# First slot's second-layer attention and feed-forward run behind the last expert products, in a newly written order of steps

### Which function is being tuned?

```python
x = layernorm(x + attn0(x))    # 16 query heads of 8, 4 kv heads, causal, inner layernorm, output product
x = layernorm(x + experts(x))  # 4 of 8 experts can be chosen, top 2, H = 704:
#   h = silu(x @ w1[e]) * (x @ w3[e]);  y[e] = h @ w2[e];  sum of cw[e] * y[e]
x = layernorm(x + attn1(x))    # one head: Q, K = x Wq, x Wk of 64; causal softmax(Q K^T / 8) @ (x Wv)
def quantum(hidden, theta, w_real, w_imag):
    imag = w_imag * sin(theta + hidden * 0.1)
    return hidden + (cos(theta) * w_real + sin(theta) * w_imag) * imag * 0.1
x = layernorm(x + relu(quantum(x @ W1 + b1)) @ W2 + b2)   # W1 128x512, W2 512x128
# x: (4, 512, 128) float32
```

### Which lines change?

The first slot's `probs1`, `probs1_turn`, `probs1_out`, `attend1`, `residual3`, `x3_out`, `x3_turn` now stand behind the last `tanh_out`, `last_down` and `last_sum` on their engines; its `ffn_up` stands behind the second slot's `tail_peaks`, in two steps, and its `wrap`, `sine`, `activate` and `rectify` go around the second slot's `x3_out` and `x3T_out`. PSUM banks are dealt out anew, and `tail_masks` no longer waits for the first slot's activations. The lists of all four engines, their first parts too, are written anew. The computation itself is the same. The lists are cut here to where the first slot moves.

```diff
-X1_BANKS, X2_BANKS, Q1_BANKS, C1_BANKS = (1, 6), (1, 6, 2), (3, 7), (4, 7)
-V1_BANKS, S1_BANKS, T1_BANKS, H1_BANKS = (4, 6), (1, 0), (3, 1), ((3, 1), (2, 6))
+X1_BANKS, X2_BANKS, Q1_BANKS, C1_BANKS = (4, 6), (1, 6, 2), (3, 7), (4, 7)
+V1_BANKS, S1_BANKS, T1_BANKS, H1_BANKS = (4, 6), (1, 0), (3, 1), ((0, 2), (6, 6))
+P1_BANKS = (3, 1)
...
 PE_ORDER = """
...
-    down:26-27 up:33 x2_turn:0 down:28-29 up:34 queries1:0 masks1:0 up:35-36 scores1:0 down:30 up:37-38 values1:0
-    down:31-32 up:39 probs1_turn:0 down:33 y_turn:4 attend1:0 down:34-35 up:40 down:36 up:41-42 x3_turn:0 down:37-38
-    theta_turn:0 y_turn:5 down:39-41 up:43 y_turn:6 last_down:0-11 ffn_up:0 masks1:1 keep:2 x2_turn:1
-    keep:6 x2_turn:2 queries1:1 keep:4 queries1:2 values1:1 keep:2 scores1:1 tail_masks:0 keep:2 tail_scores:0-1 keep:1 tail_peaks:0 keep:7 attend1:1 tail_turns:0 rows_back:0 ffn_down:0 keep:4
-    x3_turn:1 keep:8 turns_up:0-1 ffn_up:1 rows_back:1 keep:9 ffn_down:1
+    up:28-29 y_turn:3 down:24 up:30 down:25 up:31 down:26 up:32 down:27-28 up:33-34 down:29 up:35 x2_turn:0 up:36
+    down:30 queries1:0 y_turn:4 masks1:0 up:37 down:31 up:38 down:32-35 values1:0 up:39 theta_turn:0 scores1:0 up:40
+    down:36-38 up:41 down:39-40 up:42 y_turn:5 down:41 last_down:0 up:43 last_down:1-3 y_turn:6 last_down:4-11
+    probs1_turn:0 keep:23 x2_turn:1 keep:1 attend1:0 x2_turn:2 masks1:1 queries1:1 keep:1 queries1:2 values1:1
+    scores1:1 x3_turn:0 tail_masks:0 tail_scores:0-1 keep:1 tail_peaks:0 ffn_up:0 keep:1 attend1:1 ffn_up:1
+    tail_turns:0 keep:12 x3_turn:1 keep:6 rows_back:1 rows_back:0 turns_up:0-1 ffn_up:2-3 ffn_down:0 keep:1 ffn_down:1
 """
 ACT_ORDER = """
...
-    tanh_out:33-34 yT_out:4 hidden_high:30-31 tanh_out:35 hidden_high:32 tanh_out:36-37 probs1:0 v1_out:0
-    hidden_high:33-34 tanh_out:38 yT_out:5 hidden_high:35 tanh_out:39-40 hidden_high:36-37 x3T_out:0 tanh_out:41
-    hidden_high:38 theta_out:0 tanh_out:42 yT_out:6 tanh_out:43 turn_weights:0 angle:0-1 x2T_out:1-2 sine:0-1 v1_out:1 rectify:0 load_exps:1 tail_probs:0-1
-    rectify:1 load_sines:1 x3T_out:1 tail_round:0 sine:2-3 rectify:2-3
+    tanh_out:36-37 hidden_high:34-35 yT_out:5 tanh_out:38 hidden_high:36 turn_weights:0 tanh_out:39 hidden_high:37
+    theta_out:0 v1_out:0 tanh_out:40 hidden_high:38 load_sines:0 tanh_out:41-42 yT_out:6 tanh_out:43 probs1:0
+    load_exps:1 x2T_out:1-2 x3T_out:0 v1_out:1 tail_probs:0-1 angle:0 load_sines:1 angle:1 sine:0 x3T_out:1 sine:1
+    rectify:0-1 tail_round:0 sine:2-3 rectify:2-3
 """
 DVE_ORDER = """
...
-    mixture:1 queries1_out:0 hidden:34-35 maxima1:0 hidden:36-37 angles:1 own_rows:0 tail_ones:0 probs1_out:0 residual3:0
-    hidden:38-39 x3_out:0 hidden:40 y_sum:4-5 hidden:41-42 hidden:43 y_sum:6 last_sum:0 x2_variance:1
-    last_sum:1 x2_variance:2 x2_out:1-2 wrap:0-1 queries1_out:1 activate:0-1 maxima1:1 tail_peaks_out:0 own_rows:1 residual3:1 x3_out:1 residual4:0 tail_wrap:0-1 activate:2-3 last_relu:0
-    y_out_rows:0 residual4:1 y_out_rows:1
+    queries1_out:0 hidden:35-36 mixture:1 y_sum:4 hidden:37-40 own_rows:0 hidden:41-42 y_sum:5 maxima1:0 hidden:43
+    y_sum:6 last_sum:0 x2_variance:1 last_sum:1 x2_variance:2 x2_out:1 probs1_out:0 x2_out:2 residual3:0 tail_ones:0
+    queries1_out:1 x3_out:0 maxima1:1 tail_peaks_out:0 own_rows:1 residual3:1 wrap:0 x3_out:1 wrap:1 activate:0-1
+    tail_wrap:0-1 activate:2-3 last_relu:0 residual4:0-1 y_out_rows:0-1
 """
 POOL_ORDER = """
...
-    x1_root:1 hidden_low:9-13 weight_parts:12 x1_root:2 hidden_low:14-25 x2_root:0 hidden_low:26-34 x3_root:0
-    hidden_low:35-36 x3_bias:0 hidden_low:37-38 x2_root:1-2 x3_root:1 x3_bias:1 y_root:0 y_root:1
+    hidden_low:15 weight_parts:11 hidden_low:16-18 weight_parts:12 hidden_low:19-25 x2_root:0 hidden_low:26-38
+    x2_root:1-2 x3_root:0-1 x3_bias:0-1 y_root:0-1
 """
...
             def tail_masks(_):
 
                 pe.wait_ge(dve_r3, 1)
-                pe.wait_ge(dve_act, NF)
...
-            def ffn_up(s):
+            def ffn_up(n):
+                s, pair = n // 2, n % 2
                 pe.wait_ge(act_x3T, s + 1)
-                for f in range(NF):
-                    last = mm(ps[:, H1_BANKS[s][f // 2], cols(f % 2)], f1[:, cols(f)], x3T[:, s, :], start=True, stop=True)
-                    if f % 2 == 1:
-                        last.then_inc(pe_h1, 1)
+                if n == 0:
+                    pe.wait_ge(dve_m1, SLOTS)
+                for f in (2 * pair, 2 * pair + 1):
+                    last = mm(ps[:, H1_BANKS[s][pair], h1_cols(s, f)], f1[:, cols(f)], x3T[:, s, :], start=True, stop=True)
+                last.then_inc(pe_h1, 1)
```

More of the change, by code:

```diff
@@ L153 @@
 PE_ORDER = """
[L154 to L168, removed]
@@ L169 @@
-    project:2 down:11 up:17-18 y_turn:1 down:12 up:19 x1_turn:1 down:13 up:20-21 down:14 x1_turn:2 down:15-17 up:22-24
-    down:18-20 gate:1 down:21-22 up:25 y_turn:2 up:26 down:23 up:27-29 y_turn:3 down:24 up:30-31 down:25 up:32
-    down:26-27 up:33 x2_turn:0 down:28-29 up:34 queries1:0 masks1:0 up:35-36 scores1:0 down:30 up:37-38 values1:0
-    down:31-32 up:39 probs1_turn:0 down:33 y_turn:4 attend1:0 down:34-35 up:40 down:36 up:41-42 x3_turn:0 down:37-38
-    theta_turn:0 y_turn:5 down:39-41 up:43 y_turn:6 last_down:0-11 ffn_up:0 masks1:1 keep:2 x2_turn:1
@@ L174 @@
-    keep:6 x2_turn:2 queries1:1 keep:4 queries1:2 values1:1 keep:2 scores1:1 tail_masks:0 keep:2 tail_scores:0-1 keep:1 tail_peaks:0 keep:7 attend1:1 tail_turns:0 rows_back:0 ffn_down:0 keep:4
-    x3_turn:1 keep:8 turns_up:0-1 ffn_up:1 rows_back:1 keep:9 ffn_down:1
+    max_mask:0 max_scores:0 stack_in:5 max_mask:1 max_scores:1 stack_in:6 max_mask:2-3 max_scores:2-3 max_mask:4
+    stack_in:7 max_scores:4 max_mask:5 stack_in:8 max_mask:6 max_scores:5 max_mask:7 max_scores:6-7 max_mask:8-9
+    max_rows:0 stack_in:9 max_scores:8 max_mask:10-11 max_scores:9-11 values_in:0 max_mask:12 unit:0 max_mask:13
@@ new lines @@
+    unit:1 max_scores:12-13 unit:2 max_mask:14 max_scores:14 unit:3 max_rows:1 max_mask:15 max_scores:15
+    max_mask:16-17 max_scores:16-17 unit:4-5 max_mask:18-19 max_scores:18-19 max_mask:20 values:0 unit:6 max_scores:20
+    max_mask:21-22 max_scores:21-22 max_mask:23 unit:7 max_scores:23 unit:8 heads_back:0 max_mask:24-25 unit:9
+    max_scores:24 max_mask:26 unit:10 max_scores:25-26 unit:11 max_mask:27 values:1 max_scores:27 max_mask:28 values:2
+    max_scores:28 max_mask:29-30 max_scores:29 max_rows:3 max_scores:30 heads_back:1 max_mask:31-32 max_scores:31
@@ new lines @@
+    unit:12 max_scores:32 max_mask:33 unit:13 max_mask:34 max_scores:33 unit:14 max_mask:35 unit:15 max_scores:34-35
+    unit:16 max_mask:36 max_scores:36 unit:17 max_mask:37 max_scores:37 max_mask:38 unit:18 max_mask:39 max_scores:38
+    unit:19 max_scores:39 z_turn:0 max_mask:40 unit:20 max_scores:40 max_mask:41 max_scores:41 unit:21 project:0
+    max_mask:42-43 values:3 unit:22-23 max_scores:42 values:4 unit:24-25 max_scores:43 x1_turn:0 values:5 unit:26-27
+    up:0-1 weights1:0 values:6 max_rows:2 up:2 heads_back:3 unit:28-29 gate:0 down:0 unit:30-31 up:3 unit:32 up:4
@@ new lines @@
+    z_turn:1 unit:33 down:1 unit:34 up:5 unit:35 up:6 project:1 down:2 unit:36 down:3 up:7-8 unit:37 down:4 unit:38
+    values:7 unit:39 down:5 values:8 up:9 values:9 up:10 down:6 y_turn:0 heads_back:2 up:11-12 down:7-8 up:13-14
+    down:9 z_turn:2 down:10 up:15-16 down:11 project:2 up:17-18 y_turn:1 down:12 up:19 x1_turn:1 down:13 up:20-21
+    down:14 x1_turn:2 down:15-17 up:22 gate:1 up:23-24 down:18 up:25 down:19 up:26 y_turn:2 down:20-22 up:27 down:23
+    up:28-29 y_turn:3 down:24 up:30 down:25 up:31 down:26 up:32 down:27-28 up:33-34 down:29 up:35 x2_turn:0 up:36
@@ L176 @@
 """
 ACT_ORDER = """
[L178 to L187, removed]
@@ L188 @@
-    tanh_out:24 load_sines:0 tanh_out:25-26 yT_out:3 hidden_high:23 tanh_out:27 hidden_high:24-25 tanh_out:28-29
-    hidden_high:26 tanh_out:30-31 hidden_high:27 x2T_out:0 hidden_high:28 gate_tanh:1 tanh_out:32 hidden_high:29
-    tanh_out:33-34 yT_out:4 hidden_high:30-31 tanh_out:35 hidden_high:32 tanh_out:36-37 probs1:0 v1_out:0
-    hidden_high:33-34 tanh_out:38 yT_out:5 hidden_high:35 tanh_out:39-40 hidden_high:36-37 x3T_out:0 tanh_out:41
-    hidden_high:38 theta_out:0 tanh_out:42 yT_out:6 tanh_out:43 turn_weights:0 angle:0-1 x2T_out:1-2 sine:0-1 v1_out:1 rectify:0 load_exps:1 tail_probs:0-1
@@ L193 @@
-    rectify:1 load_sines:1 x3T_out:1 tail_round:0 sine:2-3 rectify:2-3
+    low_part:5-6 keys_out:2 weight_high:0 low_part:7 weight_high:1 first_part:0 keys_out:3 weight_high:2 low_part:8
+    keys_out:4 low_part:9 rows_in:0 keys_out:5 weight_high:3-4 exp:0-1 first_part:1 exp:2-3 rows_in:1 weight_high:5-6
+    exp:4-5 uT_out:0 exp:6-10 weight_high:7 exp:11 weight_high:8 first_part:3 uT_out:1 rows_in:3 exp:12-19 zT_out:0
+    weight_high:9 exp:20-21 weight_high:10 exp:22-24 x1_high:0 exp:25 first_part:2 x1T_out:0 exp:26-27 tanh_out:0
@@ new lines @@
```

(55 more changed lines are left out.)

### What does the profiler show before the change?

One profiled execution on the slowest core, in us unless ns is written; L12 is line 12 of the kernel. 1 busy time (PEld: TensorE's weight loads), 2 busy tenths in 40 slices (PEclk: granted clock), 3 DMA queues, 4 the chain that ended last, 5 costly groups with the idle time before them and its releaser, 6 DMA issues.

```text
span 130.7 us, 2869 instructions; the slowest of 8 cores (128.9 to 130.7 us)
## 1 busy us (share of the span) xinstructions
PE 122.1 (93%) x887; PEld 96.6 (74%) x887; DVE 91.6 (70%) x286; ACT 95.0 (73%) x229; POOL 74.0 (57%) x124
## 2 busy tenths in 40 slices
PE   6997599999999999999999999999999989999980
PEld 2663275474755368799399999999999989767970
DVE  5185999987996825979467669789456744893481
ACT  6485999978598879999887767574669843698160
POOL 7532887579395195169979776456462750300401
PEclk9999999999999999999999999999999999999999
DMA  3899966004684000000000000000000000000001
GB/s 95 159 200 263 299 174 217 12 0 116 132 255 160 5 0 0 0 0 5 0 0 3 0 8 0 0 5 0 0 0 0 5 3 5 0 3 0 0 0 40
DMA packets 3838, 7.06 MB, mean 54 GB/s; under 512 B 560, under 2 KB 1648, under 8 KB 3824
## 3 DMA queue, kind: packets, MB, share of 16 engines
q1 hardware_dynamic: 3824, 6.89, 19.8%
HBM read 6.75 MB, written 0.13 MB: 53 GB/s over the span
## 4 chain that ended last, share of the span: by engine, by line
PE 73%; issue 6%; DMA 5%; ACT 5%; DVE 4%; SPq 3%; POOL 2%; POOLq 0%; ACTq 0%
PE ps L754 12%; PE ps L756 11%; PE ps L755 11%; PE ps L841 8%; PE ps L854 7%; PE ps L816 6%; DMA raw<-in_up 5%; PE ps L803 2%; PE ps L931 2%; ACT work L579 1%; PE ps L942 1%; PE ps L861 1%; PE ps L1038 1%; POOL up_lo L488 1%; PE ps L826 1%
## 5 line engine op out<-in xcount | busy, mean ns | idle before, releaser
L522 POOL TENSOR_TENSOR hid_lo<-hid,hid_hi 128x256 fp32r<-128x256 f32 x39 | 27.9, 737 | 15.3 <-ACT hid_hi L640 15.0
L1178 DVE TENSOR_REDUCE negmax<-ps 128x1 f32<-128x512 f32 (+3 forms) x44 | 25.2, 631 | 1.5 <-PE ps L816 1.3
L754 PE MATMUL ps<-x_hi,up_hi 128*128 128x256 f32 x88 | 25.4, 289 | 0.0
L579 ACT ACTIVATE work<-ps 128x512 f32<-128x512 f32 x40 | 22.3, 596 | 3.6 <-PE ps L841 3.1
L756 PE MATMUL ps<-x_hi,up_lo 128*128 128x256 f32 x88 | 24.7, 280 | 0.0
L755 PE MATMUL ps<-x_lo,up_hi 128*128 128x256 f32 x88 | 24.7, 280 | 0.0
L493 POOL TENSOR_TENSOR ln_root<-mv,power 128x1 f32<-128x1 f32 (+1 forms) x13 | 7.5, 581 | 25.1 <-DVE mv L1122 25.1
L632 ACT ACTIVATE tanh<-ps 128x256 f32<-128x256 f32 x44 | 16.7, 384 | 5.7 <-PE ps L756 4.9
L1261 DVE TENSOR_TENSOR hid<-tanh,ps 128x256 f32<-128x256 f32 x33 | 13.4, 415 | 8.9 <-ACT tanh L632 6.1
L640 ACT ACTIVATE hid_hi<-hid 128x256 fp32r<-128x256 f32 x39 | 15.4, 419 | 3.1 <-DVE hid L1261 2.1
L754 PEld LDWEIGHTS ps<-x_hi,up_hi 128*128 128x128 f32 x88 | 16.6, 188 | 0.9 <-issue 0.8
(11 more groups left out here) (196 smaller groups left out, 258.8 us busy)
## 6 DMA issues: line engine op xcount, KB each, us to landing
raw<-in_down SPq DMA_DIRECT2D x4, 384.0 KB, 5.8
raw<-in_up SPq DMA_DIRECT2D x4, 384.0 KB, 6.2
raw<-in_up SPq DMA_DIRECT2D x4, 320.0 KB, 5.7
f<-in_f SPq DMA_DIRECT2D x2, 256.0 KB, 5.4
raw<-in_mask SPq DMA_DIRECT2D x1, 384.0 KB, 5.4
down_last<-in_down SPq DMA_DIRECT2D x1, 384.0 KB, 6.1
xT<-in_xT SPq DMA_DIRECT2D x2, 128.0 KB, 2.8
xres<-in_x SPq DMA_DIRECT2D x1, 256.0 KB, 4.8
```

Of the source, the lines that this page charges most:

```text
L522: gp.tensor_tensor(hid_lo[:, i % N_HID, :], hid[:, i % N_HID, :], hid_hi[:, i % N_HID, :].bitcast(FP32), ALU.subtract).then_inc(pool_hidlo, 1)
L579: sc.activation(work[:, n % NU, :], ps[:, EXACT_BANKS[n], :], ACT.Exp, scale=SCALE0).then_inc(act_exp, 1)
L754: mm(dst, hi, vhi, start=start, stop=False, skip_group_check=True)
L1178: ve.tensor_reduce(negmax[:, t, g, h0:h0 + hn], ps[:, MAX_BANKS[j], 0:hn * MAX_KEYS[t]].rearrange("p (h n) -> p h n", h=hn), axis=AX.X, op ...
```

### How fast was the old version?

| | before |
|---|---|
| device time, median of 3 | 132.42 us (132.12 to 134.14) |
| the profiled execution, its own time | 132.41 us |
| its span on the slowest core (core 5) | 130.7 us |
| spans of the 8 cores | 128.9 to 130.7 us |
| granted PE clock by core | 0.995 to 1.000 |
| PE busy | 122.1 us (93%) |
| ACT busy | 95.0 us (73%) |
| DVE busy | 91.6 us (70%) |
| POOL busy | 74.0 us (57%) |

### Did it help?

Slower: a run takes 3.0% more time than it did.

The changed kernel takes 135.83 us (135.60 to 137.31, median of 4) where the kernel before takes 132.38 us in the same runs: a ratio of 1.0305 with a 95% interval of 1.0236 to 1.0374. It is slower by 3%, outside the predicted range. The profiled execution took 135.82 us, its span on the slowest core (core 4) is 134.1 us; the spans of the 8 cores are 132.3 to 134.1 us where they were 128.9 to 130.7, so all cores lose about the same. Every ratio in this document is against runs of the kernel before in the same round and leaves slow executions out, which the medians do not, but in some of the executions that it keeps a single core had a granted clock of 0.987 and took about 2 us longer, so the mean span over the eight cores of a profiled execution, all at a granted clock of 0.99 or more, stands beside the ratios. That mean is 129.8 us before and 133.3 us after.

A forecast was written before the change was run, and what follows sets the result against it. PE was taken to bound the kernel where the first slot's steps stood before; -1.3 (packed stretch) + 1.0 (tail) - 0.2 (first part) made about half a microsecond less, 131.9 us, with a range of 130.9 to 133.0 us.

The forecast's parts named there:

- PE bounds the packed stretch, and what leaves it shortens it: Where the first slot's steps stood before, PE is nearly always busy; matmuls leaving there gain 1.3 us, table loads included.
- The table loads that left ACT: Two loads of ACT's tables leave the packed stretch, where ACT has slack: worth 0.1 us at most.
- The tail grows by 1.0 us: In the tail, PE has idle time enough, but moved DVE and ACT work stands inside the second slot's chain: +1.0 us.
- 0.3 for copies and the product with the values: Tail: first slot's probability copies and values product between the last expert rows' two turns, after tail_masks' gain: 0.3 us.
- 0.15 for a wrap: Tail: the wrap ahead of the second slot's x3_out outlasts the reciprocal root's wait by 0.15 us.
- 0.5 for the sines: Tail: first slot's activations, four relus and a sine ahead of the second slot's rounding delay it about 0.5 us more.
- The strongest counter-case named: Tail: first slot's four sets of activations and relus run wholly in series with the second slot's, adding 2.4 us: 133.3 us.
- The new lists in the first part move the time by some tenths, count -0.2: First third: ACT is fullest from 11 to 22 us, PE idles 2.5 us; new order moves tenths either way, counted -0.2 us.

### Why was the prediction wrong?

**The main cause.** The kernel became slower, by 3%, because the newly written lists put four DVE operations of the first attention's norm, the first residual norms and the expert choice just behind the start of POOL's long weight subtractions. Each is held until the subtraction ends and takes 1.6 to 1.8 us instead of 0.2 to 0.4, and PE, the engine that bounds this part, then waits for the normed or hidden rows. When only those four subtractions were made to wait for the DVE operation, with every list and operation unchanged, the kernel took 133.09 us instead of 135.83, 0.4% slower than before (ratio 1.0043, 1.0000 to 1.0086) instead of 3.05%; the mean span of its eight cores fell from 133.3 to 130.5 us, and PE stood still for 0.56 us between 36 and 88 us instead of 2.43. With the new front of the lists alone, and the first slot left where it was, the kernel took 136.86 us, 2.8% slower (2.0 to 3.6%), with a mean span of 134.15 us where it is 129.8 before. So the new front costs 4.3 us by the spans, the four holds 2.8 us of it, and the move and its new neighbours give 0.8 us back.

**"PE bounds the packed stretch, and what leaves it shortens it": right, and the size too.** It was put at 1.3 us. With the first slot moved and all else in the order of before, the stretch from the first up step to the last expert product took 63.7 us instead of 64.7, 1.0 us less; with the back of the changed lists behind the front of before it took 63.4 us, 1.3 us less. With the move alone the whole kernel took 131.72 us, a ratio of 0.9874 (0.9774 to 0.9974), and its mean span was 129.0 us instead of 129.8. The table loads that left ACT were counted as next to nothing; no run takes them out alone.

**"The tail grows by 1.0 us": too large.** From the last product to the end of the span takes 19.8 us before, 20.0 after, and 20.1 with the move alone: 0.2 to 0.3 us. The 1.0 us was made of 0.3 for copies and the product with the values, 0.15 for a wrap and 0.5 for the sines, and no row carries these three. The first slot's activations and relus do stand in front of the second slot's rounding, but the rounding starts 13.3 us after the last product's start (127.39 less 114.07) where it was 13.0 (123.95 less 110.94), so all that stands ahead of it costs 0.3 us. That much of it fits into waits for the second slot's transpose and products, and that `tail_masks` no longer waits for the activations, is the likely reason; no run parts the two. The strongest counter-case named, 2.4 us in the tail, lay in the wrong place too, and its 133.3 us stood outside the stated range.

**"The new lists in the first part move the time by some tenths, count -0.2": this is the step that failed.** Measured with the new front alone it is +2.8% (2.0 to 3.6%), some 3.7 us of 132.4, and 4.3 us by the mean spans. No rival was set up for it. The step looked at ACT's fill and at PE's 2.5 us of idle time between 11 and 22 us. PE's idle time there did shrink, to 0.5 us, with 59 matmuls in that stretch instead of 47, and it bought nothing: PE stood still 2.1 us more between 36 and 88 us. What was not read is which DVE operation meets which POOL operation. The trace before had the clue in small: at 90.43 us two norms of 128 columns took 1.44 us together, with POOL busy on `hid_lo` (0.74 us each) from 90.36 to 91.78 us, where two such norms take 0.6 us alone. In the new POOL list (`weight_parts` steps are the subtractions, `root` steps give a norm's reciprocal root) the subtraction `weight_parts:6` stands behind `z_root:0`, which releases `z_out:0` on DVE, where it was ahead of it before; `weight_parts:7` directly behind `x1_root:0`, which releases `x1_out:0`, where it was ahead too; and `weight_parts:11` two places behind `x1_root:2`, at 77.8 us instead of 63.8. The expert choice slid from 53.3 to 59.6 us on DVE and so met `weight_parts:10` at 60.7 us. The four held operations take 1.6 + 1.6 + 1.8 + 1.8 us less 0.2 to 0.4 each, so about 5.5 us of DVE time, and 2.8 us of it reached the kernel's time, since PE had been busy for 51.67 of 52 us there.

The Trainium skill, "SBUF — State Buffer", section "Who interferes with whom", states the rule: VectorE and GpSimd share one pair of SBUF ports as an exclusive lock, which a VectorE copy, cast or `tensor_scalar` in a two-port mode takes, and an operation with two SBUF inputs takes against a GpSimd operation that reads SBUF; whichever is first has it for its whole instruction, and the other "fully blocks". The trace agrees, though it doesn't show whether the two-port mode was on: the held operations are a `tensor_scalar` from SBUF to SBUF (1.76 us) and a `tensor_tensor` of two SBUF tiles (1.76 us for 32 columns), while `hid<-tanh,ps`, which has one input in PSUM, keeps its 0.41 us at 79.60 us beside POOL's `hid_lo` of 79.55 us.

**What stays open.** The kernel with the four waits (ratio 1.0043, mean span 130.5 us) is still slower than the one with the old front and the changed back (132.72 us, 0.9947 with an interval of 0.9889 to 1.0006, mean span 129.0 us). In the stretch from the first up step to the last product PE stands still for 1.14 us in the former and 0.26 in the latter, and its matmuls cover 64.54 us and 63.11. Candidates are shorter holds behind POOL's `hid_lo` (0.5 us each), a cast on DVE of 1.35 us at 7.9 us beside POOL's `xres` addition (ahead of that stretch), and the `values` steps that stand singly instead of in groups. No run here parts them. The new back itself costs nothing: its mean span is that of the move alone.

### What carries over to other kernels?

Where DVE and POOL both work in SBUF, an engine's list can't be rewritten by fill alone: a long POOL operation that starts just ahead of a short DVE operation can hold it for nearly its whole length, and here four such holds, 5.5 us of DVE time, cost 2.8 us. Read the DVE operations whose duration varies for one shape, and place or hold back POOL's long operations so that they start behind them; a wait on the semaphore of the DVE step does it, and four of them were worth about 2.6% here. A change that does two things, a move and a new order, is to be costed as two: here the move alone gained 0.8 to 0.9 us and the new front of the lists alone lost 4.3 us, both by the mean span of the cores.

### What did the runs show of the hardware beyond what was expected?

Cutting POOL's subtraction of 640 or 768 columns into pieces of 128 raised its cost from 1.56 and 1.84 us to 5 and 6 times 0.46 us, 2.3 and 2.8 us. And a waiting DVE operation doesn't always come next when POOL's operation ends. In the kernel before with the pieces, the timeline of DVE and POOL has one norm of 128 columns that took 3.01 us:

```profile
70.51 1.06 POOL L495 TENSOR_TENSOR ln_root<-mv,power 128x1 f32<-128x1 f32 x2
...
71.41 3.01 DVE L1129 TENSOR_SCALAR attn<-att,mv,ln_root 128x128 f32<-128x128 f32 x1
...
71.54 2.80 POOL L524 TENSOR_TENSOR hid_lo<-hid,hid_hi 128x256 fp32r<-128x256 f32 x4
```

It began while POOL's last `ln_root` ran and stood through all four of POOL's following operations, which came without a gap. The Trainium skill's "SBUF — State Buffer", section "Who interferes with whom", gives the pair to whichever issues first, for that instruction. By that the DVE operation would have had its turn when `ln_root` ended; here it stood through five of POOL's instructions, four of which began after it, and the measurement decides. So a row of short POOL operations can hold DVE as long as one long one, or longer.
